# Projection units over four PSUM banks, and the router's products with high and low weights side by side

### Which function is being tuned?

```python
def ffn(x, Wr, W1, b1, W2, b2):                  # E = 8 experts, only the last is used
    probs = softmax(x @ Wr.T, axis=-1)
    h = gelu(x @ W1[7] + b1[7])
    return (h @ W2[7] + b2[7]) * probs[:, 7:8]

def attention(x, ...):
    Q, K, V = split(x @ w_qkv.T + b_qkv);  Q, K = rope(Q), rope(K)
    iq = x @ w_iq.T + b_iq;  ik = x @ w_ik.T + b_ik;  iw = x @ w_iw.T + b_iw
    index_scores = sum over 4 heads of relu(iq . ik) * iw
    # softmax attention over the 64 best keys of each query, then w_o

x = x + 0.5 * ffn(layernorm(x));  x = x + attention(layernorm(x));  x = x + 0.5 * ffn(layernorm(x))
```

### What was edited?

The projection units of the first stage go in turn through four banks, `hp`'s two and `tp`'s two; the waits of TensorE name the reader of the unit four before. One wait is new: the third Q/K unit, the first in `tp`, waits until the next group's turned rows are split. The router's high and low weights lie side by side in one tile of 16 columns. One product with the high rows gives high by high in partitions 0 to 7 and low by high in 8 to 15; a second product adds high by low to the first eight. After the turn, VectorE copies the second half out of PSUM and adds the first half to it. The router's part is the same in both feed-forwards.

```diff
-        w.wrh = sb(outer, nc, "wrh", [P, DC, E], FP32R)
-        w.wrl = sb(outer, nc, "wrl", [P, DC, E], FP32R)
+        w.wr = sb(outer, nc, "wr", [P, DC, 2 * E], FP32R)
...
-        rt = bank("rt", [P, RT, E])
+        rt = bank("rt", [P, RT, 2 * E])
+        units = [hp[:, 0, :], hp[:, 1, :], tp[:, 0, :], tp[:, 1, :]]
+        UNIT_I, UNIT_IK, UNIT_V = NQK, NQK + DC, NQK + DC + 1
...
                 for c in range(DC):
-                    ins = three(rp[0:E, :], (w.wrh[:, c, :], w.wrl[:, c, :]), (xTh[:, c, :], xTl[:, c, :]),
-                                c == 0, c == DC - 1)
+                    pe.matmul(rp[0:2 * E, :], w.wr[:, c, :], xTh[:, c, :], start=(c == 0), stop=False)
+                    ins = pe.matmul(rp[0:E, :], w.wr[:, c, 0:E], xTl[:, c, :], start=False, stop=(c == DC - 1))
...
             def project_qk(g, n):
-                if n >= 2:
-                    pe.wait_ge(qk_read, g * NQK + n - 1)
+                if n == 2 and (not isinstance(g, int) or g < NG - 2):
+                    pe.wait_ge(xTl_set, (g + 3) * DC)
...
             def project_i(g):
                 for n in range(DC):
-                    pe.wait_ge(qk_read, g * NQK + 2 + n + 1)
-                    turned(n, n * P, P, w.wiqh, w.wiql).then_inc(i_done, 1)
-                pe.wait_ge(i_read, g * NI + 1)
-                turned(DC, 0, ID, w.wikh, w.wikl).then_inc(i_done, 1)
+                    pe.wait_ge(qk_read, g * NQK + n + 1)
+                    turned(UNIT_I + n, n * P, P, w.wiqh, w.wiql).then_inc(i_done, 1)
+                pe.wait_ge(qk_read, g * NQK + 3)
+                turned(UNIT_IK, 0, ID, w.wikh, w.wikl).then_inc(i_done, 1)
 
             def project_v(g):
                 for r in range(RT):
-                    if r < 2:
-                        pe.wait_ge(i_read, g * NI + 2 + r)
+                    if r == 0:
+                        pe.wait_ge(qk_read, g * NQK + 4)
                     else:
-                        pe.wait_ge(v_read, g * RT + r - 1)
+                        pe.wait_ge(i_read, g * NI + r)
...
             def router_max(g):
                 dve.wait_ge(rt_done, g + 1)
-                n = step(dve.reduce_max(rm[:], rt[:], AX.X))
+                n = step(dve.tensor_copy(rl[:], rt[:, :, E:2 * E]))
                 dve.wait_ge(dve_step, n)
-                dve.tensor_tensor(rx[:], rt[:], rm[:].unsqueeze(2).to_broadcast([P, RT, E]),
+                n = step(dve.tensor_tensor(rl[:], rt[:, :, 0:E], rl[:], ALU.add))
+                dve.wait_ge(dve_step, n)
+                n = step(dve.reduce_max(rm[:], rl[:], AX.X))
+                dve.wait_ge(dve_step, n)
+                dve.tensor_tensor(rx[:], rl[:], rm[:].unsqueeze(2).to_broadcast([P, RT, E]),
                                   ALU.subtract).then_inc(rx_set, 1)
```

More of the change, by code:

```diff
@@ L162, in ffn_project_phase @@
         hl = buf("hl", [P, FC, GR], FP32R)
-        rs = buf("rs", [E, GR])
+        rs = buf("rs", [2 * E, GR])
+        rl = buf("rl", [P, RT, E])
         re = buf("re", [P, RT, E])
@@ L227, in ffn_project_phase, with unit @@
         rp = bank("rp", [P, GR])
-        rt = bank("rt", [P, RT, E])
+        rt = bank("rt", [P, RT, 2 * E])
         vo = rp[:].rearrange("p (c n) -> p c n", c=DC)
+        units = [hp[:, 0, :], hp[:, 1, :], tp[:, 0, :], tp[:, 1, :]]
+        UNIT_I, UNIT_IK, UNIT_V = NQK, NQK + DC, NQK + DC + 1
+        def unit(n):
+            return units[n % len(units)]
         yT = yp[:].rearrange("p r d -> p (r d)").rearrange("p (c n) -> p c n", c=DC)
@@ L493, in ffn_up @@
                         for r in range(RT):
-                            ins = pe.transpose(rt[:, r, :], rs[:, r * P:(r + 1) * P], w.ident[0:E, 0:E])
+                            ins = pe.transpose(rt[:, r, :], rs[:, r * P:(r + 1) * P], w.ident[0:2 * E, 0:2 * E])
                         ins.then_inc(rt_done, 1)
@@ L511, in turned @@
                 for c in range(DC):
-                    ins = three(hp[0:m, n % 2, :], (wh[:, c, lo:lo + m], wl[:, c, lo:lo + m]),
+                    ins = three(unit(n)[0:m, :], (wh[:, c, lo:lo + m], wl[:, c, lo:lo + m]),
                                 (yTh[:, c, :], yTl[:, c, :]), c == 0, c == DC - 1)
@@ L522, in project_i @@
                 for n in range(DC):
-                    pe.wait_ge(qk_read, g * NQK + 2 + n + 1)
-                    turned(n, n * P, P, w.wiqh, w.wiql).then_inc(i_done, 1)
-                pe.wait_ge(i_read, g * NI + 1)
-                turned(DC, 0, ID, w.wikh, w.wikl).then_inc(i_done, 1)
+                    pe.wait_ge(qk_read, g * NQK + n + 1)
+                    turned(UNIT_I + n, n * P, P, w.wiqh, w.wiql).then_inc(i_done, 1)
+                pe.wait_ge(qk_read, g * NQK + 3)
+                turned(UNIT_IK, 0, ID, w.wikh, w.wikl).then_inc(i_done, 1)
             def project_v(g):
                 for r in range(RT):
-                    if r < 2:
-                        pe.wait_ge(i_read, g * NI + 2 + r)
+                    if r == 0:
+                        pe.wait_ge(qk_read, g * NQK + 4)
                     else:
-                        pe.wait_ge(v_read, g * RT + r - 1)
+                        pe.wait_ge(i_read, g * NI + r)
                     rs_ = slice(r * P, (r + 1) * P)
                     for c in range(DC):
-                        ins = three(hp[:, (r + 1) % 2, 0:D + IH], (yTh[:, c, rs_], yTl[:, c, rs_]),
+                        ins = three(unit(UNIT_V + r)[:, 0:D + IH], (yTh[:, c, rs_], yTl[:, c, rs_]),
                                     (w.wvwh[:, c, :], w.wvwl[:, c, :]), c == 0, c == DC - 1)
@@ L626, in index_queries @@
                     act.wait_ge(i_stored, g * (4 * DC + 2) * 16)
-                act.activation(iqh[:, c, :], hp[:, c, :], ACT.Identity, bias=w.biqc[:, c:c + 1]).then_inc(iqh_set, 1)
-                act.activation(iqf[:, c, :], hp[:, c, :], ACT.Identity, bias=w.biqc[:, c:c + 1]).then_inc(i_read, 1)
+                act.activation(iqh[:, c, :], unit(UNIT_I + c), ACT.Identity, bias=w.biqc[:, c:c + 1]).then_inc(iqh_set, 1)
+                act.activation(iqf[:, c, :], unit(UNIT_I + c), ACT.Identity, bias=w.biqc[:, c:c + 1]).then_inc(i_read, 1)
             def index_keys(g):
@@ L633, in index_keys @@
                     act.wait_ge(ikl_set, g)
-                act.activation(ikh[:], hp[0:ID, 0, :], ACT.Identity, bias=w.bikc[:]).then_inc(ikh_set, 1)
-                act.activation(ikf[:], hp[0:ID, 0, :], ACT.Identity, bias=w.bikc[:]).then_inc(i_read, 1)
+                act.activation(ikh[:], unit(UNIT_IK)[0:ID, :], ACT.Identity, bias=w.bikc[:]).then_inc(ikh_set, 1)
+                act.activation(ikf[:], unit(UNIT_IK)[0:ID, :], ACT.Identity, bias=w.bikc[:]).then_inc(i_read, 1)
             def projected_high(g):
@@ L644, in ffn @@
                 act.wait_ge(router_done, g + 1)
-                act.activation(rs[:], rp[0:E, :], ACT.Copy).then_inc(rs_set, 1)
+                act.activation(rs[:], rp[0:2 * E, :], ACT.Copy).then_inc(rs_set, 1)
                 for f in range(FC):
@@ L907, in products @@
                     dve.wait_ge(rot_set, 2 * g + n // 2)
-                bank = hp[:, n % 2, :]
+                bank = unit(n)
                 for t, k in ((rc, 0), (rsn, 1)):
@@ L926, in values @@
                     dve.wait_ge(v_done, g * RT + r + 1)
-                    dve.tensor_tensor(vf[:, r, :], hp[:, (r + 1) % 2, 0:D + IH], w.bvw[:], ALU.add).then_inc(v_read, 1)
+                    dve.tensor_tensor(vf[:, r, :], unit(UNIT_V + r)[:, 0:D + IH], w.bvw[:], ALU.add).then_inc(v_read, 1)
             def index_keys_low(g):
@@ L981, in router_split @@
                 dve.wait_ge(wr_loaded, 16)
-                dve.tensor_copy(w.wrh[:], wrf).then_inc(wr_set, 1)
+                dve.tensor_copy(w.wr[:, :, 0:E], wrf).then_inc(wr_set, 1)
                 dve.wait_ge(wr_set, 1)
-                dve.tensor_tensor(w.wrl[:], wrf, f32(w.wrh[:]), ALU.subtract).then_inc(wr_set, 1)
+                dve.tensor_tensor(w.wr[:, :, E:2 * E], wrf, f32(w.wr[:, :, 0:E]), ALU.subtract).then_inc(wr_set, 1)
             def value_weights():
```

### What does the profiler show before the change?

How to read it: one execution, slowest core, us unless ns; L and a number is a source line. 1 busy time by engine, 2 the same in 40 slices (tenths; PEclk the granted TensorE clock), 3 DMA queues, 4 the chain that set the end, 5 groups by cost and what they waited for, 6 DMA issues and landing times. The chain is left out here.

```text
span 2495.7 us, 51881 instructions
## 1 busy us (share of the span) xinstructions
PE 2409.1 (97%) x14316; PEld 2045.9 (82%) x14316; DVE 2019.7 (81%) x8835; ACT 1717.5 (69%) x2263; POOL 1389.1 (56%) x907
## 2 busy tenths in 40 slices
PE   7999999999869999999999999999999988999999
PEld 5878888788748888888888888888888877888888
DVE  6777777777668999999999999999999985666675
ACT  5454545454468889899899989999999963434342
POOL 3224242424368888888888888888888850000000
PEclk9999999999989999999999999999999998999999
DMA  4356565657781111341112511114311101221221
GB/s 128 80 166 161 155 167 149 168 147 177 203 244 46 51 51 51 101 152 51 51 51 67 185 51 51 51 52 135 115 51 51 51 30 49 60 67 59 63 63 42
DMA packets 222992, 239.52 MB, mean 96 GB/s; under 512 B 34785, under 2 KB 167905, under 8 KB 222945
## 3 DMA queue, kind: packets, MB, share of 16 engines
q1 hardware_dynamic: 220256, 236.87, 33.4%
q10 hardware_dynamic: 2688, 2.10, 0.3%
HBM read 142.30 MB, written 96.60 MB: 96 GB/s over the span
## 5 line engine op out<-in xcount | busy, mean ns | idle before, releaser
L1871 DVE MAX8 cand<-sc 128x8 f32<-128x32 f32 x4096 | 401.6, 185 | 0.1
L1827 POOL TENSOR_TENSOR u<-u,relus 128x1024 f32<-128x1024 f32 x126 | 303.5, 2408 | 18.1
L1824 POOL TENSOR_TENSOR u<-u,relus 128x1024 f32<-128x1024 f32 x126 | 302.9, 2404 | 18.1
L1821 POOL TENSOR_TENSOR u<-u,tie 128x1024 f32<-128x1024 f32 x126 | 303.4, 2408 | 10.5
L1712 ACT ACTIVATE relus<-relus,iw 128x1024 f32<-128x1024 f32 x252 | 290.6, 1153 | 12.0
L1563 PE MATMUL op<-v,pTh 128*128 128x256 f32 x1024 | 296.5, 290 | 0.1
L1564 PE MATMUL op<-v,pTl 128*128 128x256 f32 x1024 | 289.9, 283 | 0.0
L1565 PE MATMUL op<-v,pTh 128*128 128x256 f32 x1024 | 289.7, 283 | 0.0
L1703 ACT ACTIVATE relus<-tp_shared 128x1024 f32<-128x1024 f32 x256 | 260.0, 1016 | 17.8 <-PE tp_shared L1579 17.5
L1703 ACT ACTIVATE relus<-zp_odd 128x1024 f32<-128x1024 f32 x256 | 260.1, 1016 | 3.9 <-DVE sc L1863 2.2
L1855 DVE TENSOR_TENSOR pTl<-pt,pTh 128x512 fp32r<-128x512 f32 x256 | 176.7, 690 | 81.1 <-ACT pTh L1719 76.8
(11 more groups left out here) (230 smaller groups left out, 7298.4 us busy)
## 6 DMA issues: line engine op xcount, KB each, us to landing
iq<-iq_scratch SPq DMA_DIRECT2D x64, 256.0 KB, 3.8
iq_odd<-iq_scratch SPq DMA_DIRECT2D x64, 256.0 KB, 3.8
qT<-qT_scratch SPq DMA_DIRECT2D x64, 256.0 KB, 2.6
kT<-kT_scratch SPq DMA_DIRECT2D x64, 256.0 KB, 4.5
v<-v_scratch SPq DMA_DIRECT2D x32, 512.0 KB, 5.8
xaa<-in_x SPq DMA_DIRECT2D x16, 512.0 KB, 3.5
xra<-in_x SPq DMA_DIRECT2D x16, 512.0 KB, 6.3
csa<-in_cs_t SPq DMA_DIRECT2D x16, 512.0 KB, 6.3
```

Of the source, the lines that this page charges most:

```text
L1821: pool.tensor_tensor(u[:, keys], u[:, keys], tie[:], ALU.add).then_inc(pool_step, 1)
L1824: pool.tensor_tensor(u[:, keys], u[:, keys], relus[:, 2, keys], ALU.add).then_inc(pool_step, 1)
L1827: pool.tensor_tensor(u[:, keys], u[:, keys], relus[:, 1, keys], ALU.add).then_inc(u_set, 1)
L1871: n = step(dve.max(ranks[:, g, :], quads[:, g // (BLOCK // GRP), g % (BLOCK // GRP), :, :]))
```

### How fast was the old version?

| what | value |
|---|---|
| profiled execution, its own time | 2497.55 us |
| its span | 2495.7 us |
| TensorE busy | 2409.1 us (97%) |
| VectorE busy | 2019.7 us (81%) |
| ScalarE busy | 1717.5 us (69%) |
| GpSimd busy | 1389.1 us (56%) |
| 200 to 400 us (first stage): TensorE, VectorE, ScalarE busy | 192.22, 157.19, 107.53 us |
| 2200 to 2300 us (second feed-forward): the same | 100.00, 65.71, 40.24 us |
| granted clock at 200 to 400, 600 to 700, 2200 to 2300 us | 1.00, 0.93, 1.00 |

### Did it help?

The kernel now needs 1.6% less time.

| | before | changed |
|---|---|---|
| median of four runs | 2498.22 us (2495.82 to 2499.39) | 2459.04 us (2455.04 to 2459.52) |
| ratio to before | | 0.9841, 95% interval 0.9829 to 0.9853 |
| profiled execution, its own time | 2497.55 us | 2455.04 us |
| its span | 2495.7 us | 2453.2 us |
| TensorE busy in the span | 2409.1 us | 2387.9 us |

The account below looks back on a forecast made before the run. TensorE was taken to bound both feed-forward stages. Router 7.5 + 7.5, banks 36, less 4 for new waits, gave 47 us; with 3 kept back for the last group, 44 us: predicted 2454 us, range 2444 to 2468.

Parts of the forecast that it names:

- The banks: First stage, last Q/K unit to the turn: four banks give back 2.4 us per group, up to 36 us in all.
- The count of groups: First stage: 15 groups give the gain of the four banks, up to 36 us together.
- The router in the first stage: Two of six products go, 0.47 us per group, 7.5 us; a Gelu wait takes back 0.25 us per group, 4 us.
- The router in the second feed-forward: Two of six products go, 7.5 us over 16 groups; VectorE, busy 66%, hides its two small extra operations.
- TensorE's full 100.00 us of 100: Second feed-forward: TensorE is busy all of it, so every product taken out shortens the end unless another engine takes over.
- The last group: End of the first stage: its projections follow no feed-forward and go at VectorE's pace, so 3 us are kept back.
- The clock: Fuller first stage granted 0.90 instead of 1.00: its 570 us grow by some 63, total about 2517 us; slower 0.03.

### Why was the prediction right, and in which step it was wrong?

The kernel became 39.2 us faster (2498.2 to 2459.0 us, ratio 0.984 with interval 0.983 to 0.985); forecast were 44 us. The main cause is the second pair of banks of PSUM (the memory in which TensorE sums its products) for the projection units of the first feed-forward stage: with the banks changed alone and the router left as it was, the kernel took 2461.9 us, 36 us less than before. A step of the prediction that should have given 7.5 us gave 0.5, and the last group's projections gave 5 us where 3 us had been taken off.

**The banks: right.** The prediction read from the timeline that TensorE spent 9.45 us on 7.05 us of products, from the last Q/K unit to the turn, because a unit had to wait for VectorE's or ScalarE's reading of the unit two before it, and said that four banks give the 2.4 us back. Afterwards that stretch took 7.06 us, and with the banks alone a steady group went from 41.22 to 38.84 us, 2.38 us less. The Trainium skill, in Perfetto Trace Analysis, section Optimization Strategy, says that a gap repeating on the engine that should be full can mean that PSUM or SBUF has no room for the next tile. By that rule, this trace agrees: the two gaps of 0.89 and 0.62 us stood in every steady group and went with the two added banks.

**The count of groups: somewhat too high.** The prediction counted 15 groups at the full gain. Thirteen distances between ScalarE's copies of the router's result, one in each group, show it (535.6 us before, 500.7 after, 2.68 us each with the router's part). The first distance holds no projections: the second router copy comes at 52.2 us and the first Q/K product at 66.3. It even was 2.0 us longer in the changed kernel's trace (38.2 us against 36.2), but it scatters: a second trace of the changed kernel has 36.6 us. The second distance gained 1.0 us. The fifteenth group's projections lie behind the last copy, and up to the turn of the last group's rows 1.7 us were gained.

**The router in the first stage: right, the loss a little smaller than assumed.** Of the router's 0.47 us per group the prediction took 0.25 us off, as the third hidden unit would come to wait for the Gelu of the first. With the router's part alone a group took 40.90 us, 0.32 us less than before, so 0.15 us was lost. The third hidden unit started 0.06 us late, and its first product took 0.11 us longer than usual to the next start.

**The router in the second feed-forward: wrong.** "In the second, VectorE is busy 66%, so its two small extra operations hide", and 7.5 us were booked. A group took 25.35 us before and after, and all groups together became 0.5 us shorter. The added copy and addition put 0.46 us ahead of the normalisation of the next group's rows, and TensorE turns those rows right behind the last hidden unit: from the last hidden product to the second product's first it was 1.07 us and became 1.51. Two idle copies added to the old kernel at that place made each group 0.44 us longer (2505.2 us in all). Put behind the last hidden unit's split, the same operations cost nothing: 24.90 us a group, 2450.7 us in all. The share of busy time was the wrong thing to ask. VectorE has its idle time around the second product; from the second hidden unit's split to the normalisation it works without a pause, and its last row came only just in time even before. It shows in the starts: the normalisation's four rows, 1.38 us long, start 0.79 us before the turn, which takes 0.84 us; the last row ends at 2226.60 us and TensorE turns it from 2226.68.

The prediction also took TensorE's full 100.00 us of 100 to mean that every product taken out shortens the end, as long as no other engine takes over; VectorE did take over, for the short stretch before the turn. After the change that share was 100.00 as well, with TensorE losing 0.44 us in each group, since a matmul's record lasts 0.39 us where its step is 0.23. The Trainium skill says in Perfetto Trace Analysis, section Identifying the Most-Contended Engine, that the busy share of the matmuls is not a good measure of how close a kernel is to roofline, because pipelined instructions look smaller in the trace. This trace agrees that the share misleads, but here the records look longer than the steps, 0.39 us against 0.23, and so hide waits.

**The last group: wrong, the other way.** The prediction held 3 us back, as the last group's projections go at VectorE's pace, though its 15 groups did not count that group's gain in the first place. From the turn of the last group's rows for its projections to the attention's first scores it took 51.17 us before and 46.15 after, 5.0 us less; with the banks alone 47.3. The gain lies between the first and the last product of these projections, 20.1 us before and 14.0 after; the rest became 1.1 us longer. Before, TensorE stood there 3.15 us for VectorE's reading of a Q/K unit, since VectorE first finished the rotation of the two units before it, and 0.63 us for ScalarE's reading of the index keys; with four banks it does not stand at either place. The clock has a part in it too: behind the stand of 3.15 us the granted clock was 0.50 (1.2 GHz) from 676.8 to 682.5 us, and 13 products took 5.71 us where 13 steps of 0.23 us are 3.0. In the changed kernel a stand of 2.92 us ahead of the first Q/K product, for VectorE's low part of its rows, was followed by 7 products at that clock, in 3.10 us; behind a stand of 2.73 us at the same place of the kernel before the products kept to 0.23 us. No run separates the clock's part, some 1.2 us by these rows, from that of the waits.

**The clock.** The prediction's strongest way to a slower kernel was a lower clock in the fuller first stage. It did not come. The granted clock from 100 to 600 us was 1.00 before and after, with TensorE busy 481 and 500 us.

The forecast of 44 us thus came near partly by luck, by errors of opposite sign. In the second feed-forward 7.5 us were forecast and 0.5 measured. In the first stage, up to the turn of the last group's rows, 39.5 were forecast and 36.4 measured (33.9 between the first and the last router copy, 1.7 behind the last, 0.8 before the first). For the last group 3 us were taken off and 5.0 gained. With 0.5 us in the attention this adds up to the 42.5 us between the traces, but for rounding. The medians are 3 us closer together; the attention alone scatters by 3 us from run to run, so no more can be said of that difference.

### What carries over to other kernels?

Whether a small operation hides is asked of the path it stands on: take what the bounding engine next reads from that engine, and compare when it is written with when it is wanted; an engine that is 66% busy can have a stretch without any slack. Where an operation's result is wanted late, it goes behind those whose results are wanted early: here the same four operations, moved behind the normalisation and the last split, were worth 0.45 us in each group. And a gap that repeats behind "the reader of the unit two before" is worth more banks wherever another tile's banks are free at that time.

### What did the runs show of the hardware that was not expected?

The second product's 96 matmuls of 256 columns took 11.38 us in most groups of the second feed-forward. In one group of the kernel before and in two of the changed one they took 10.96 us, at the same granted clock of 1.00: 0.1185 and 0.114 us for each. This makes the few groups of 24.92 us among those of 25.35. No group showed it in the kernel before with two small VectorE operations added, nor in the changed kernel with the router's operations last. The cause is open.
